# Layer 0 attention: the causal mask as an add on DVE instead of matmuls on PE

## The chip, the core and the metric

The kernel runs on one core of one Trainium2 chip. The metric is the device time of one execution in microseconds, the median of several runs. PE is the matrix engine (TensorE), DVE the vector engine, ACT the scalar engine, POOL is GpSimd, and SP issues DMAs.

## The reference

Two transformer layers with adaptive layer norm over x of shape (16, 256, 128): batches of 256 tokens with 128 channels. Layer 0 is a causal attention with 16 heads of 8 channels and relative position embeddings, then a mixture of 8 experts; layer 1 is a sparse attention and another mixture of experts. The change touches layer 0's attention alone:

```python
q, k, v = jnp.split(x @ Wattn + battn, 3, axis=-1)        # then (b, 16 heads, t, 8)
rel = jnp.tril(idx[:, None] - idx[None, :])
rk, rv = embk[rel], embv[rel]
att = jnp.einsum('bhtd,bhsd->bhts', q, k) * scale + jnp.einsum('bhtd,tsd->bhts', q, rk)
causal = idx[None, :] <= idx[:, None]
att = jax.nn.softmax(jnp.where(causal[None, None], att, -jnp.inf), axis=-1)
y = jnp.einsum('bhts,bhsd->bhtd', att, v) + jnp.einsum('bhts,tsd->bhtd', att, rv)
return y @ Wproj + bproj
```

## The kernel before

The program runs in phases, one behind the other: an opening phase (`open_phase`: loads, the first layer norm, q, k and v, and constant tables), layer 0's attention (`rel_attention_phase`), layer 0's experts, layer 1's attention, layer 1's experts. Within a phase each engine has its own list of instructions in a fixed order, written out in the code, and semaphores hold an instruction until what it needs is there.

In `rel_attention_phase` a batch of 256 queries is worked in four **rounds** of 64 queries (`m` counts rounds over all 16 batches, 64 in all; `j = m % 4` is the round in its batch). A round has two blocks of 32 queries, `s = 0` and `s = 1`. It sees the keys up to its last query, `n = keys(m)` = 64, 128, 192 or 256 of them. Its scores lie in four PSUM banks, `ps_s` (one for each group of four heads), the first block's `n` columns and then the second's. A partition of a bank is one of 4 tiles of 8 queries, 4 heads and 8 queries. `ps_s` exists once, so all rounds share it.

The score matmuls of a round (`scores`) are, in this order: q times k (L797, four matmuls for each block, one for each group of 32 rows; the first block over `n - 32` keys, the second over `n`); the causal mask (L800, four bf16 matmuls of the 0/1 matrix `query_rows` with the table `future`, which holds a large negative number at keys behind the query and 0 elsewhere, over the last 64 columns of both blocks); and the relative positions (L809, 32 matmuls). The last one raises `score`.

DVE then runs `shift(m)`: it waits for `score`, takes the maximum of each row (L922), and writes the scores minus the maximum to `prob` (L925), which raises `subbed`. PE waits for `subbed` before it scores round m + 1. ACT takes the exponential (L963), which raises `expd`. Behind `shift(m)` DVE sums the rows of the round before (L931), and in a batch's first round it normalises an earlier batch (L940, L942) and inverts the row sums (L935).

Between `scores(m)` and `scores(m + 1)` PE does work of earlier rounds: it transposes `prob` (`turn`, L824), multiplies with the relative values (`rel_values`, L836) and with v (`values`, L850), spreads the denominators (L857), folds (L866) and projects (L872); which of these come in which round is written out in the loop over `STEPS`. ACT copies the transposed tiles out of PSUM (L970), POOL masks, folds and prepares the next batch's q.

The tables of the mask are made in the opening phase: POOL numbers rows and keys (L357, L358) and makes `query_rows` (L391 to L396), DVE makes `future` (L594 to L596).

Of the kernel before, what the change touches and what calls it, by code (L numbers as in the profile page):

```python
# [10 lines left out]
ALU = mybir.AluOpType  # L11
# [3 lines left out]
I32 = mybir.dt.int32  # L15
U32 = mybir.dt.uint32
BF16 = mybir.dt.bfloat16

P = 128
B, T, C, H = 16, 256, 128, 16  # L20
# [3 lines left out]
CH = 512  # L24
# [7 lines left out]
TB = 8  # L32
# [5 lines left out]
def view(ap, offset, dims):  # L38

    return bass.AP(ap.tensor, ap.offset + offset, [list(ap.ap[0])] + dims)  # L40
# [172 lines left out]
GROUPS = H // 4  # L213
QUADRANT = 4 * HD
BLOCK = 4 * TB
NB = T // BLOCK
PAIR = 2 * BLOCK
# [30 lines left out]
def open_phase(nc, d, k, a):  # L248

    with ExitStack() as ctx:  # L250
# [95 lines left out]
        def _(pool):  # L346
            step = Chain(pool, pool_step)
# [27 lines left out]
            m = a.head_rows[:, :, :]  # L375
# [16 lines left out]
            for p in range(4):  # L392
                q = a.query_ones[QUADRANT * p:QUADRANT * (p + 1), :, :, :]
                step(pool.affine_select(out=q, in_=q, compare_op=ALU.not_equal, fill=1.0, base=0,
                                        pattern=[[-TB, 4], [0, 4], [-1, TB]], channel_multiplier=1))
            step(pool.tensor_copy(a.query_rows[:, :], view(a.query_ones[:, 0, 0, :], 0, [[1, P]])))  # L396

            step(pool.memset(a.own_rows[:, :], 1.0))
            own = view(a.own_rows[:, :], 0, [[4, 4], [1, 4]])
# [5 lines left out]
            m = view(a.fold[:, 0, :], 0, [[5 * HD, 4], [1, HD]])  # L405
# [148 lines left out]
        def _(dve):  # L554
# [36 lines left out]
                                  view(bv[:, :], 0, [[0, 4], [1, C]]), ALU.add).then_inc(v_copied, 1)  # L591

            dve.wait_ge(iota_ready, 1)
            step(dve.tensor_scalar(a.row_part[:, :], a.row_no[:, :], BLOCK - 1, None, ALU.bitwise_and))  # L594
            step(dve.tensor_copy(a.row_t[:, :], a.row_part[:, :]))
            step(dve.tensor_scalar(a.future[:, :, :], a.key_no[:, :, :], a.row_t[:, 0:1], NEG, ALU.is_gt, ALU.mult))  # L596
            dve.wait_ge(exp_ready, 1)
            def silu(l):
# [42 lines left out]
def rel_attention_phase(nc, k, a):  # L641

    with ExitStack() as ctx:
# [3 lines left out]
        def sem(n):  # L647
            return phase_semaphore(nc, k, n)
# [17 lines left out]
        turned, copied, rel_done, rel_copied, rel_masked = (sem(n) for n in ("turned", "copied", "rel_done", "rel_copied", "rel_masked"))  # L666
        inv_copied, y_ready, projd, gated, added = (sem(n) for n in ("inv_copied", "y_ready", "projd", "gated", "added"))
        summed, inv_ready, inv_spread, inv_turned = (sem(n) for n in ("summed", "inv_ready", "inv_spread", "inv_turned"))
        folded = sem("folded")
        block = ctx.enter_context(nc.Block())  # L670
        PAIRS = NP * B
        STEPS = PAIRS + NP + 1
# [43 lines left out]
        def rows(p):  # L716

            return slice(QUADRANT * p, QUADRANT * (p + 1))

        def split(ap, m):  # L720

            n = keys(m)
            return view(ap, 0, [[2 * T, GROUPS], [n, 2], [1, n]])
# [62 lines left out]
        def _(pe):  # L786
            def scores(m):
                b, j = place(m)
                n = keys(m)
                if j == 0:  # L790
                    pe.wait_ge(a.diag_ready, b + 1)
                    pe.wait_ge(a.rel_ready, b + 1)
                wait(pe, subbed, m)
                for s in range(2):
                    for p in range(GROUPS):
                        seen = n - BLOCK * (1 - s)
                        pe.matmul(ps_s[:, p, s * n:s * n + seen], a.q_diag[rows(p), b % 2, 2 * j + s, :],  # L797
                                  a.kT[rows(p), b * T:b * T + seen], start=s == 0, stop=False, skip_group_check=True)
                for p in range(GROUPS):
                    pe.matmul(view(ps_s[:, p, :], n - PAIR, [[n, 2], [1, PAIR]]), a.query_rows[rows(p), :], a.future[rows(p), :, :],  # L800
                              start=False, stop=False, skip_group_check=True)
                for s in range(2):
                    for hp in range(2):
                        for i in range(4):
                            for z in range(2):
                                tile = 4 * (2 * j + s) + i
                                near = slice(max(0, TB * tile - NREL), TB * (tile + 1))
                                at = T + TB * z - TB * tile
                                x = pe.matmul(ps_s[rows(i), 2 * z + hp, s * n + near.start:s * n + near.stop],  # L809
                                              a.q_rel[64 * z:64 * (z + 1), b % 2, tile, hp, :],  # L810
                                              a.e_rel[64 * z:64 * (z + 1), at + near.start:at + near.stop], start=False, stop=True,
                                              skip_group_check=True)
                x.then_inc(score, 1)
# [103 lines left out]
        @block.vector  # L917
        def _(dve):
            def shift(m):
                n = keys(m)  # L920
                dve.wait_ge(score, m + 1)
                dve.tensor_reduce(neg_max[:, m % 2, :, :], split(ps_s[:, 0, :], m), AX.X, ALU.max, negate=True).then_inc(maxed, 1)  # L922
                dve.wait_ge(maxed, m + 1)
                wait(dve, turned, turns(m - 1) if m >= 2 else 0)
                dve.tensor_tensor(split(prob[:, m % 2, 0, :], m), split(ps_s[:, 0, :], m),  # L925
                                  view(neg_max[:, m % 2, :, :], 0, [[2, GROUPS], [1, 2], [0, n]]), ALU.add).then_inc(subbed, 1)

            def row_sums(m):
                b, j = place(m)
                dve.wait_ge(expd, m + 1)  # L930
                dve.tensor_reduce(row_sum[:, b % 2, :, 2 * j:2 * j + 2], split(prob[:, m % 2, 0, :], m), AX.X, ALU.add).then_inc(summed, 1)  # L931

            def invert(b):
                dve.wait_ge(summed, NP * (b + 1))
                dve.reciprocal(row_inv[:, b % 2, :, :], row_sum[:, b % 2, :, :]).then_inc(inv_ready, 1)  # L935

            def normalize(b):
                dve.wait_ge(folded, 2 * (b + 1))
                dve.wait_ge(inv_turned, b + 1)
                dve.tensor_copy(inv_y[:, :], ps_y[:, 1, :]).then_inc(inv_copied, 1)  # L940
                dve.wait_ge(inv_copied, b + 1)
                dve.tensor_tensor(y_T[:, b % 2, :], ps_y[:, 0, :], inv_y[:, :], ALU.mult).then_inc(y_ready, 1)  # L942

            for m in range(STEPS):
                b, j = place(m)
                if exists(m):
                    shift(m)
                if m == 0:
                    dve.memset(probT[P // 2:P, 0, :, 0:2, :], 0.0)
                    dve.memset(probT[P // 2:P, 2, :, 0:2, :], 0.0).then_inc(low_clear, 1)  # L950
                if j == 0 and b >= 2:
                    normalize(b - 2)
                if exists(m - 1):
                    row_sums(m - 1)
                if j == 0 and 1 <= b <= B:
                    invert(b - 1)
# [1407 lines left out]
def layer0_attention(nc, d, k):  # L2364
    with ExitStack() as ctx:
        def sb(n, s, dt=F32):
            return ctx.enter_context(nc.sbuf_tensor(n, s, dt))
# [7 lines left out]
        a.head_mask, a.t_mask = sb("head_mask", [P, 4]), sb("t_mask", [P, TB])  # L2375
        a.head_rows, a.own_query = sb("head_rows", [P, 4, HD]), sb("own_query", [P, 4, TB])
        a.fold, a.own_rows = sb("fold", [P, 4, QUADRANT]), sb("own_rows", [P, 4 * 4])
        a.row_no, a.row_part, a.row_t = sb("row_no", [P, 1], I32), sb("row_part", [P, 1], I32), sb("row_t", [P, 1])
        a.key_no, a.future = sb("key_no", [P, 2, PAIR]), sb("future", [P, 2, PAIR], BF16)
        a.query_ones, a.query_rows = sb("query_ones", [P, 4, 4, TB]), sb("query_rows", [P, P], BF16)  # L2380
        a.q_spread = sb("q_spread", [P, 2, 2 * 4, T])
        a.q_diag = sb("q_diag", [P, 2, NB, P])
# [39 lines left out]
```

## Time and profile before

| | |
|---|---|
| median of 3 timed runs | 1296.57 us (1292.76 to 1300.36) |
| the profiled execution | 1283.02 us, span 1281.3 us |
| mean granted clock of PE | 0.929 of full speed |
| busy: PE, DVE, ACT, POOL | 1048.9, 813.7, 710.8, 673.7 us |
| first score matmul of layer 0's attention | at 49.08 us |
| last round's score matmuls begin | at 419.36 us |

The span runs from the first to the last instruction; the execution's own time has what lies around it as well. The rows further down come from this one profiled execution. An engine's line says when an instruction started and how long it took; what stands in brackets is how long the engine had been idle before it and whose result ended that. PEld is PE's weight load, which overlaps its matmuls.

### The profile page before, as it was taken

What the parts mean: (1) busy time and instruction counts of PE and PEld (TensorE: products, weight loads), DVE (VectorE), ACT (ScalarE), POOL (GpSimd) and SP (SyncE); (2) the same over time, 40 slices, a digit from 0 to 9 for tenths busy, and PEclk for the clock granted to TensorE, in tenths of its full rate; (3) what the DMA queues carried; (4) which work ended last, traced back from release to release, by engine and by line L of the source; (5) the groups of instructions that cost most, each with busy time, mean ns of one, the idle gap of its engine ahead of it and who ended that gap; (6) DMA issues with size and microseconds to landing.
All of it is one profiled execution on the core that took longest, in us unless ns stands there. A gap on an engine that the chain in (4) does not pass through costs nothing. (4 is left out here: it accounts for less than half of the span.)

```text
span 1281.3 us, 40257 instructions
## 1 busy us (share of the span) xinstructions
PE 1048.9 (82%) x16287; PEld 827.8 (65%) x16287; DVE 813.7 (64%) x1610; ACT 710.8 (55%) x1559; POOL 673.7 (53%) x695
## 2 busy tenths in 40 slices
PE   7699999999999766677887596999964599999873
PEld 5477777777777655566766353555543588888762
DVE  6777787787787568100000485999967646767665
ACT  6455565565565455343344573677754566666544
POOL 7656776876777400577776102232310158887750
PEclk9889999999999976899999697999988799999997
DMA  5522222222220030555557500000032156565657
GB/s 150 147 46 45 53 45 50 48 48 51 45 45 5 3 83 1 152 166 152 151 151 185 142 1 2 6 6 6 6 50 69 53 166 186 174 192 173 186 155 201
DMA packets 171640, 115.17 MB, mean 90 GB/s; under 512 B 58144, under 2 KB 149632, under 8 KB 171328
## 3 DMA queue, kind: packets, MB, share of 16 engines
q1 hardware_dynamic: 162368, 93.97, 29.5%
q0 software_dynamic: 9088, 18.63, 4.9%
q8 instruction: 130, 2.13, 0.7%
q14 instruction: 54, 0.44, 0.1%
HBM read 93.78 MB, written 17.71 MB: 87 GB/s over the span
## 5 line engine op out<-in xcount | busy, mean ns | idle before, releaser
L2027 ACT ACTIVATE act_x_m<-ps_h_x_m,fc_bias_x_m 128x256 f32<-128x256 f32 (+1 forms) x480 | 186.0, 449 | 159.8 <-PE ps_h_x_m L1985 151.0
L1985 PE MATMUL ps_h_x_m<-x_T_x_m,fc_x_m 128*128 128x256 f32 (+1 forms) x960 | 207.0, 367 | 4.8 <-issue 1.9
L2135 POOL DMA_INDIRECT x_rows_x_m<-h_dram,token_m x142 | 139.8, 984 | 107.7 <-POOLq L1692 68.2
L970 ACT ACTIVATE probT<-ps_t 128x512 f32<-128x512 f32 (+1 forms) x208 | 118.7, 594 | 135.8 <-PE ps_t L824 134.6
L1985 PEld LDWEIGHTS ps_h_x_m<-x_T_x_m,fc_x_m 128*128 128x128 f32 x960 | 168.7, 198 | 24.6 <-issue 4.3
L2145 POOL DMA_INDIRECT y_dram<-y_x_m,dest_m x142 | 141.0, 993 | 63.7 <-issue 37.6
L746 POOL TENSOR_TENSOR rel_y<-rel_raw,own_rows 128x1024 f32<-128x1024 f32 x64 | 130.6, 2041 | 40.1 <-ACT rel_raw L978 40.1
L2004 PE MATMUL ps_o_x_m<-proj_x_m,act_x_m 128*128 128x128 f32 x1136 | 143.5, 279 | 4.7 <-DVE act_x_m L2049 4.7
L922 DVE TENSOR_REDUCE neg_max<-ps_s 128x8 f32<-128x512 f32 (+1 forms) x64 | 95.4, 1490 | 80.7 <-PE ps_s L809 80.7
L2004 PEld LDWEIGHTS ps_o_x_m<-proj_x_m,act_x_m 128*128 128x128 f32 x1136 | 135.7, 195 | 5.7 <-DVE act_x_m L2049 5.5
L2071 DVE TENSOR_TENSOR y_x_m<-ps_o_x_m,out_rows_m 128x256 f32<-128x256 f32 (+1 forms) x40 | 15.8, 394 | 174.9 <-PE ps_o_x_m L2004 174.9
L824 PE MATMUL ps_t<-ident,prob 128*128 128x128 f32 x640 | 96.8, 287 | 7.7 <-ACT prob L963 7.3
L925 DVE TENSOR_TENSOR prob<-ps_s,neg_max 128x512 f32<-128x512 f32 (+1 forms) x64 | 95.4, 1491 | 2.2
L931 DVE TENSOR_REDUCE row_sum<-prob 128x8 f32<-128x512 f32 (+1 forms) x64 | 94.4, 1474 | 0.0
L963 ACT ACTIVATE prob<-prob 128x512 f32<-128x512 f32 (+1 forms) x64 | 81.4, 1272 | 22.3 <-DVE prob L925 22.3
L824 PEld LDWEIGHTS ps_t<-ident,prob 128*128 128x128 f32 x640 | 69.7, 143 | 25.1 <-issue 11.2
L1994 PE MATMUL ps_x_x_m<-ident,x_rows_x_m 128*128 128x128 f32 x142 | 32.7, 303 | 64.2 <-DMA x_rows_x_m<-h_dram,token_m 63.9
L809 PE MATMUL ps_s<-e_rel,q_rel 64*32 64x136 f32 (+13 forms) x4096 | 72.5, 257 | 4.3 <-issue 4.2
L243 POOL TENSOR_TENSOR q_rel<-q_spread,t_mask 128x2048 f32<-128x2048 f32 x16 | 73.2, 4575 | 4.9 <-DMA q_spread<-q_dram 4.9
L1537 ACT ACTIVATE probT<-ps_t 128x512 f32<-128x512 f32 (+1 forms) x96 | 53.7, 593 | 39.4 <-PE ps_t L1434 38.5
L1994 PEld LDWEIGHTS ps_x_x_m<-ident,x_rows_x_m 128*128 128x128 f32 x142 | 17.0, 144 | 85.0 <-DMA x_rows_x_m<-h_dram,token_m 82.7
L758 POOL TENSOR_TENSOR inv_diag<-row_inv,own_query 128x1024 f32<-128x1024 f32 x16 | 30.6, 1914 | 75.9 <-DVE row_inv L935 75.9
(312 smaller groups left out, 2066.4 us busy)
## 6 DMA issues: line engine op xcount, KB each, us to landing
q_spread<-q_dram SPq DMA_DIRECT2D x256, 64.0 KB
fc_x_m<-L_ffn_c_fc SPq DMA_DIRECT2D x40, 256.0 KB
proj_x_m<-L_ffn_c_proj SPq DMA_DIRECT2D x40, 256.0 KB
fc_x_m<-L_ffn_Wi SPq DMA_DIRECT2D x40, 256.0 KB
fc_x_m<-L_ffn_Wg SPq DMA_DIRECT2D x40, 256.0 KB
proj_x_m<-L_ffn_Wo SPq DMA_DIRECT2D x40, 256.0 KB
got_m<-y_dram SPq DMA_DIRECT2D x32, 256.0 KB, 5.0
h_dram<-h_rows_m SPq DMA_DIRECT2D x16, 256.0 KB, 2.3
```

What stands on the lines that cost most here:

```text
L746: pool.tensor_tensor(view(rel_y[:, u % 3, 4 * (m % 2), 0, :], 0, [[16, 4 * H], [4, 4], [1, 4]]), view(rel_raw[:, m % 3, :], 0, [[4, 4 * H] ...
L824: x = pe.transpose(ps_t[:, t % 2, p * P:(p + 1) * P], prob[:, m % 2, p, u * P:(u + 1) * P], k.ident[:, :])
L922: dve.tensor_reduce(neg_max[:, m % 2, :, :], split(ps_s[:, 0, :], m), AX.X, ALU.max, negate=True).then_inc(maxed, 1)
L925: dve.tensor_tensor(split(prob[:, m % 2, 0, :], m), split(ps_s[:, 0, :], m), view(neg_max[:, m % 2, :, :], 0, [[2, GROUPS], [1, 2], [0, n] ...
L931: dve.tensor_reduce(row_sum[:, b % 2, :, 2 * j:2 * j + 2], split(prob[:, m % 2, 0, :], m), AX.X, ALU.add).then_inc(summed, 1)
L963: act.activation(p_, p_, ACT.Exp).then_inc(expd, 1)
L970: act.activation(probT[to:to + n, store(m, ch), :, (2 * j + s) % 4, :], ps_t[row:row + n, t % 2, :].rearrange("p (g c) -> p g c", g=GROUPS ...
L1985: m = pe.matmul(ps_h[:, l, g, f % 2, 0:w], fc[:, slot, l, f * P:(f + 1) * P], x_T[:, slot % 2, 0:w], start=True, stop=True)
L2004: m = pe.matmul(ps_o[:, s % 2, h * P:(h + 1) * P], act1[:, s % 2, f, h * P:(h + 1) * P], proj[:, s, f, :], start=f == 0, stop=f == FK - 1)
L2027: m = act.activation(out[:, slot % 2, f, 0:w], ps_h[:, l, g, f % 2, 0:w], ACT.Tanh if l else ACT.Gelu, scale=0.5 if l else 1.0, bias=fc_bi ...
L2135: pool.indirect_dma_start(out=x_rows[:, slot, h, :], out_offset=None, in_=k.h_dram, in_offset=bass.IndirectOffsetOnAxis(ap=r.token[:, c:c ...
L2145: pool.indirect_dma_start(out=k.y_dram, out_offset=bass.IndirectOffsetOnAxis(ap=r.dest[:, c:c + 1], axis=0), in_=y[:, slot, h, :], in_offs ...
```

## The change

The four mask matmuls of a round are left out, and with them `query_rows`. The first block's q times k goes over all `n` keys. DVE adds `future`, now float32 and with rows that stand for the queries of `ps_s`'s partitions, to the last 64 columns of both blocks in all four banks, in place, ahead of the maximum, and waits for its own result (`future_out`). The rows of `future` are numbered in the opening phase with three more DVE instructions.

```diff
@@ open_phase, gpsimd
-            step(pool.tensor_copy(a.query_rows[:, :], view(a.query_ones[:, 0, 0, :], 0, [[1, P]])))
@@ open_phase, vector
-            step(dve.tensor_scalar(a.row_part[:, :], a.row_no[:, :], BLOCK - 1, None, ALU.bitwise_and))
-            step(dve.tensor_copy(a.row_t[:, :], a.row_part[:, :]))
+            step(dve.tensor_scalar(a.row_part[:, 0:1], a.row_no[:, :], TB - 1, None, ALU.bitwise_and))
+            step(dve.tensor_scalar(a.row_part[:, 1:2], a.row_no[:, :], 5, None, ALU.logical_shift_right))
+            step(dve.tensor_scalar(a.row_part[:, 1:2], a.row_part[:, 1:2], 3, None, ALU.logical_shift_left))
+            step(dve.tensor_tensor(a.row_part[:, 0:1], a.row_part[:, 0:1], a.row_part[:, 1:2], ALU.add))
+            step(dve.tensor_copy(a.row_t[:, :], a.row_part[:, 0:1]))
             step(dve.tensor_scalar(a.future[:, :, :], a.key_no[:, :, :], a.row_t[:, 0:1], NEG, ALU.is_gt, ALU.mult))
@@ rel_attention_phase, tensor, scores
                 for s in range(2):
                     for p in range(GROUPS):
-                        seen = n - BLOCK * (1 - s)
-                        pe.matmul(ps_s[:, p, s * n:s * n + seen], a.q_diag[rows(p), b % 2, 2 * j + s, :],
-                                  a.kT[rows(p), b * T:b * T + seen], start=s == 0, stop=False, skip_group_check=True)
-                for p in range(GROUPS):
-                    pe.matmul(view(ps_s[:, p, :], n - PAIR, [[n, 2], [1, PAIR]]), a.query_rows[rows(p), :], a.future[rows(p), :, :],
-                              start=False, stop=False, skip_group_check=True)
+                        pe.matmul(ps_s[:, p, s * n:(s + 1) * n], a.q_diag[rows(p), b % 2, 2 * j + s, :],
+                                  a.kT[rows(p), b * T:b * T + n], start=s == 0, stop=False, skip_group_check=True)
@@ rel_attention_phase, vector, shift
                 dve.wait_ge(score, m + 1)
+                edge = view(ps_s[:, 0, :], n - PAIR, [[CH, GROUPS], [n, 2], [1, PAIR]])
+                dve.tensor_tensor(edge, edge, view(a.future[:, :, :], 0, [[0, GROUPS], [PAIR, 2], [1, PAIR]]), ALU.add).then_inc(future_out, 1)
+                dve.wait_ge(future_out, m + 1)
                 dve.tensor_reduce(neg_max[:, m % 2, :, :], split(ps_s[:, 0, :], m), AX.X, ALU.max, negate=True).then_inc(maxed, 1)
```

PE's order at the start of round m = 1 (the second of batch 0; `kT` and `q_diag` are k and q, `e_rel` and `q_rel` the relative positions' operands, the numbers the output's shape). Before:

```order
L797 MATMUL ps_s<-kT,q_diag 128x96 [waits subbed]
L797 MATMUL ps_s<-kT,q_diag 128x96 x3
L797 MATMUL ps_s<-kT,q_diag 128x128 x4
L800 MATMUL ps_s<-future,query_rows 128x2x64 x4
L809 MATMUL ps_s<-e_rel,q_rel 32x72 x2
```

And with the change:

```order
L798 MATMUL ps_s<-kT,q_diag 128x128 [waits subbed]
L798 MATMUL ps_s<-kT,q_diag 128x128 x7
L807 MATMUL ps_s<-e_rel,q_rel 32x72 x2
L807 MATMUL ps_s<-e_rel,q_rel 32x80 x2
L807 MATMUL ps_s<-e_rel,q_rel 32x88 x2
```

The four mask matmuls are gone, and the first block's four go over 128 keys instead of 96; what the sequence waits for is the same.

DVE's order in rounds m = 1 and m = 2 (`neg_max` is the negated maximum, `prob` the shifted scores, `row_sum` the sums of the round before). Before:

```order
L922 TENSOR_REDUCE neg_max<-ps_s 128x8 [waits score]
L925 TENSOR_TENSOR prob<-ps_s,neg_max 128x4x256 [waits maxed]
L931 TENSOR_REDUCE row_sum<-prob 128x4x2 [waits expd]
L922 TENSOR_REDUCE neg_max<-ps_s 128x8 [waits score]
L925 TENSOR_TENSOR prob<-ps_s,neg_max 128x4x384 [waits turned,maxed]
```

And with the change:

```order
L921 TENSOR_TENSOR ps_s<-ps_s,future 128x4x2x64 [waits score]
L923 TENSOR_REDUCE neg_max<-ps_s 128x8 [waits future_out]
L926 TENSOR_TENSOR prob<-ps_s,neg_max 128x4x256 [waits maxed]
L932 TENSOR_REDUCE row_sum<-prob 128x4x2 [waits expd]
L921 TENSOR_TENSOR ps_s<-ps_s,future 128x4x2x64 [waits score]
L923 TENSOR_REDUCE neg_max<-ps_s 128x8 [waits future_out]
L926 TENSOR_TENSOR prob<-ps_s,neg_max 128x4x384 [waits turned,maxed]
```

The add stands between `score` and the maximum in every round, and the maximum now waits for the add instead of PE.

## Rows read from the trace of the kernel before

**Rows 1.** Spans and mean granted clock of the core.

```profile
core 0: 1281.3 us, clock 0.929
```

**Rows 2.** Busy time (count) by stretch: PE, PEld, DVE, ACT, POOL; clock; DMA share, GB/s.

```profile
49.00:70.70 21.70, 14.05 (x424) 10.75 (x425) 15.58 (x13) 10.51 (x17) 11.35 (x7) 0.83 0.41 118
70.70:403.80 333.10, 313.75 (x10330) 251.59 (x10331) 259.34 (x209) 195.96 (x308) 243.97 (x140) 0.99 0.25 45
...
800.00:945.00 145.00, 128.37 (x1182) 77.88 (x1180) 138.02 (x125) 103.17 (x186) 38.83 (x74) 0.99 0.08 5
```

**Rows 3.** Waits, 47 to 425 us: who for whom: us in total, times, longest.

```profile
DVE neg_max L922 <- PE ps_s L809: 80.7, 52, 3.2
...
PEld ps_s L809 <- issue: 17.2, 59, 1.5
...
PE ps_s L797 <- DVE prob L925: 11.7, 17, 2.6
```

**Rows 4.** Timeline, rounds 2, 3, 0, 1: start us, us, engine, instruction [idle before].

```profile
201.88 0.88 PE L797 MATMUL ps_s<-kT,q_diag 32*128 32x160 f32 x16
...
202.58 0.23 PE L800 MATMUL ps_s<-future,query_rows 32*128 32x128 bf16 x4
...
202.74 1.20 PE L809 MATMUL ps_s<-e_rel,q_rel 64*32 64x136 f32 x64
...
204.00 1.76 DVE L922 TENSOR_REDUCE neg_max<-ps_s 128x8 f32<-128x1536 f32 x1 [3.02 <-PE ps_s L809]
...
205.79 1.76 DVE L925 TENSOR_TENSOR prob<-ps_s,neg_max 128x1536 f32<-128x1536 f32 x1
...
207.61 1.09 PE L797 MATMUL ps_s<-kT,q_diag 32*128 32x224 f32 x16
...
212.27 2.29 DVE L925 TENSOR_TENSOR prob<-ps_s,neg_max 128x2048 f32<-128x2048 f32 x1
...
214.71 0.67 PE L797 MATMUL ps_s<-kT,q_diag 32*128 32x32 f32 x16 [0.32 <-DVE prob L925]
...
216.92 0.69 DVE L925 TENSOR_TENSOR prob<-ps_s,neg_max 128x512 f32<-128x512 f32 x1
...
220.07 0.73 PE L797 MATMUL ps_s<-kT,q_diag 32*128 32x96 f32 x16
...
221.89 1.22 DVE L922 TENSOR_REDUCE neg_max<-ps_s 128x8 f32<-128x1024 f32 x1 [0.91 <-PE ps_s L809]
...
223.15 1.22 DVE L925 TENSOR_TENSOR prob<-ps_s,neg_max 128x1024 f32<-128x1024 f32 x1
...
224.42 0.88 PE L797 MATMUL ps_s<-kT,q_diag 32*128 32x160 f32 x16
```

**Rows 5.** Timeline, the first and the last handover from DVE to PE.

```profile
51.54 0.69 DVE L925 TENSOR_TENSOR prob<-ps_s,neg_max 128x512 f32<-128x512 f32 x1
...
52.29 0.54 PE L797 MATMUL ps_s<-kT,q_diag 32*128 32x96 f32 x4 [1.51 <-DVE prob L925]
...
417.55 1.76 DVE L925 TENSOR_TENSOR prob<-ps_s,neg_max 128x1536 f32<-128x1536 f32 x1
...
419.36 0.47 PE L797 MATMUL ps_s<-kT,q_diag 32*128 32x224 f32 x4
```

**Rows 6.** Groups by form: count | busy us, mean ns | idle before us.

```profile
L925 DVE TENSOR_TENSOR prob<-ps_s,neg_max 128x512 f32<-128x512 f32 x14 | 9.7, 691 | 0.5
...
L797 PE MATMUL ps_s<-kT,q_diag 32*128 32x256 f32 x112 | 8.5, 374 | 0.0
...
L797 PE MATMUL ps_s<-kT,q_diag 32*128 32x192 f32 x112 | 7.1, 321 | 0.0
...
L1834 DVE TENSOR_TENSOR late_m<-late_m,last_m 128x512 f32<-128x512 f32 x1 | 0.7, 691 | 0.0
```

**Rows 7.** Timeline of the opening phase, DVE.

```profile
3.36 0.15 DVE L595 CAST row_t<-row_part 128x1 f32<-128x1 int32 x1
...
15.53 0.18 DVE L571 RECIPROCAL rstd<-std 128x4 f32<-128x4 f32 x1 [3.00 <-ACT std L505]
```

More of the change, by code:

```diff
@@ L668, in rel_attention_phase @@
         summed, inv_ready, inv_spread, inv_turned = (sem(n) for n in ("summed", "inv_ready", "inv_spread", "inv_turned"))
-        folded = sem("folded")
+        folded, future_out = sem("folded"), sem("future_out")
         block = ctx.enter_context(nc.Block())
@@ L2377, in layer0_attention @@
         a.fold, a.own_rows = sb("fold", [P, 4, QUADRANT]), sb("own_rows", [P, 4 * 4])
-        a.row_no, a.row_part, a.row_t = sb("row_no", [P, 1], I32), sb("row_part", [P, 1], I32), sb("row_t", [P, 1])
-        a.key_no, a.future = sb("key_no", [P, 2, PAIR]), sb("future", [P, 2, PAIR], BF16)
+        a.row_no, a.row_part, a.row_t = sb("row_no", [P, 1], I32), sb("row_part", [P, 2], I32), sb("row_t", [P, 1])
+        a.key_no, a.future = sb("key_no", [P, 2, PAIR]), sb("future", [P, 2, PAIR])
         a.query_ones, a.query_rows = sb("query_ones", [P, 4, 4, TB]), sb("query_rows", [P, P], BF16)
```

## The prediction

> **What bounds the kernel now.** I first read the span [rows 1] and the table of stretches [rows 2]: the change lives in layer 0's attention, whose steady part is the stretch 70.7 to 403.8 us. There PE is busy 313.75 of 333.1 us and DVE 259.34, so at a glance PE is the limit and DVE has room for more. The waits of the stage [rows 3] say the same in a misleading way: DVE waits 80.7 us in total for the score matmuls, PE's score matmuls wait only 11.7 us for DVE. What decides is the timeline of one batch [rows 4], because the score banks `ps_s` exist once. A round is a ring: PE scores (L797 to L809), DVE takes the maximum (L922) and subtracts it (L925), and only then may PE score the next round. Look in [rows 4] at how long after L925's end the next L797 starts. I count a batch's rounds from 0 to 3.
>
> - After round 1: L925 ends at 223.15 + 1.22 = 224.37, L797 starts at 224.42: 0.05 us.
> - After round 2: 205.79 + 1.76 = 207.55, then 207.61: 0.06 us.
> - After round 3: 212.27 + 2.29 = 214.56, then 214.71: 0.15 us.
> - After round 0: 216.92 + 0.69 = 217.61, then 220.07: 2.46 us.
>
> 0.05 us is also the gap where PE has nothing else at all to do, in the first handover of the stage (51.54 + 0.69 = 52.23, then 52.29, behind 1.51 us of idling), and in the last (417.55 + 1.76 = 419.31, then 419.36) [rows 5]. So in three rounds of four PE starts as soon as DVE lets it. That PE shows almost no idle time means that its other work happens to last just as long as DVE's; it isn't slack. Only round 0 has slack.
>
> **The change part by part.**
>
> *The add on DVE.* Each of the 64 rounds gets a TENSOR_TENSOR over 4 x 2 x 64 = 512 elements per partition, between the last score matmul and the maximum, with a wait on its own result behind it. No row shows DVE writing to PSUM. Nearest are adds over 512 elements: L925's reads PSUM and takes 691 ns, L1834's reads and writes SBUF alone and takes 691 ns too [rows 6]. Below, I see nothing that would make an add of 512 elements shorter. Above, I take twice that, 1.38 us, if reading and writing the same bank took turns. I take 0.69, since in these rows it makes no difference where an operand lies. The wait costs what the same kind of wait costs between L922 and L925, 204.00 + 1.76 = 205.76 to 205.79, 0.03 us [rows 4]. Together 0.72 us in a round. Queued behind it on DVE are the maximum, the subtraction and the row sums of the round before; ACT's exponential and PE's next scores wait for the subtraction.
>
> The Trainium skill (VectorE: DVE Perf Modes, the section on the TRN2 errata) gives a higher fixed part for a PSUM source than for an SBUF one, 120 against 58 cycles; an estimate from that table is 632 cycles or 0.66 us for this add, and by it the sum below would be about 1.4 us smaller. The rows don't agree that the source matters: 691 ns from either memory [rows 6].
>
> *The mask matmuls leave PE.* Four bf16 matmuls of 128 columns go from each round. They hold the score sequence from 202.58 to 202.74, 0.16 us [rows 4]. But the last L797 matmul ends at 201.88 + 0.88 = 202.76, the last L800 at 202.58 + 0.23 = 202.81, and the first L809, which uses another tile shape (64 rows by 32 columns instead of 32 by 128), starts at 202.74, 0.07 us before the older shape has ended. I expect L809 to keep that distance to whatever comes last: without L800 it moves up 0.05 us, not 0.16. *The first block's longer matmuls* give that back: 32 more columns. L797 takes 374 ns at 256 columns and 321 at 192 [rows 6], 0.83 ns a column, and a float32 matmul runs as two records (112 of them for the 56 calls of 14 rounds), so 2 x 32 x 0.83 = 0.053 us. Net for PE: 0. Bounds: a gain of 0.16 - 0.05 = 0.11 us a round, and a loss of 0.05 if the shape change costs more behind float32.
>
> *The sum.* 63 handovers from DVE to PE lie in the stage. A handover with no slack pays 0.72 us, one with slack pays what is left. Counted over the trace in the manner of [rows 4], from the first to the last pair [rows 5]:
> - after round 0: 15 of 16 have 1.97 us of slack or more and pay nothing; batch 0's pays fully;
> - after round 1: 13 pay fully, one pays 0.21, two nothing;
> - after round 2: 10 fully, five pay 2.07 together, one nothing;
> - after round 3: 14 fully, one 0.53.
>
> 38 x 0.72 = 27.4, plus 2.8 for the seven in part, plus 0.72 for the last round, whose exponential PE only waits for: **30.9 us**.
>
> *What round 0 hides.* There PE's other work ends 2.46 us after L925, and covers the 0.72. DVE's own cover is thinner: normalising, the long row sum and the reciprocal run behind L925, and DVE then idles 0.91 us before the next maximum [rows 4]. With the add, 0.19 remains. If that were gone too, each of 15 batches would pay up to 0.72, 10.8 us more; I see no reason.
>
> *Setup.* DVE makes the mask's row number with three more instructions at the start, each some 0.15 + 0.03 us by the row of a present one, about 0.55 us; POOL loses one copy. DVE waits 3.00 us for ACT later in the opening [rows 7], so I count 0, with 0.55 as the upper bound. Nothing else moves: the loads of `q_spread` and the POOL work are paced by rounds and get more time.
>
> The profiled execution took 1283.02 us (span 1281.3), 13.55 below the median of the timed runs, 1296.57. The sum gives 1313.9 for such an execution, and **1327.5 us** for a median.
>
> **The rivals.**
>
> *DVE has room, PE is relieved: faster.* In the stretch DVE idles 73.8 us, and 64 x 0.72 = 46 would fit. If PE's other work, not the subtraction, ended last before the scores, the add would be free and PE would gain up to 0.11 us in 48 rounds, 5.3 us: 1291. It needs slack of more than 0.72 us after rounds 1 to 3; three handovers of 47 have that. Against it stand the 0.05 to 0.15 us of [rows 4]. Chance 0.03. *No difference*: the same with two thirds of the sum covered and PE's 5.3 us gained, 30.9 / 3 - 5.3 = +5 us: 1302. Chance 0.04.
>
> *PE's stumbles are swallowed.* PE waits 17.2 us in 59 pieces before L809 for nothing the profile shows [rows 3], and similar pieces elsewhere lengthen rounds. If those outside the handovers' count hide in the new waits, and PE saves its 0.11 us (5 us), half the sum is left: +13 to +20, about 1313. Chance 0.08.
>
> *The add is slow.* At 1.38 us with 0.03, 38 handovers pay 0.69 more and those in part nearly as much: 30.9 + 45 x 0.69 = +62, and some of round 0 appears: 1359. Between 0.85 and that, chance 0.07.
>
> *The clock falls.* PE gets about 31 us more of idling in the stretch. In the first rounds, where PE was busy 14.05 of 21.70 us, the granted clock was 0.83 of full speed, so some of that ran at the lower level, 1.2 GHz, instead of 2.4; in the steady stretch it was 0.99 [rows 2]. At 0.83, the 313.75 us of PE work would be 313.75 x 0.99 / 0.83 = 374, so the stretch grows by 41 us with every wait gone and by 72 with the new waits on top: about 1350. Against it: busy would be 313.75 of 364, 0.86, and the stretch 800 to 945, with 128.37 of 145.00, 0.89, was granted 0.99 [rows 2]. Chance 0.04. The Trainium skill (TensorE: Matmul & The Clock Gate, Part 1) says that the throttled state is the default and activity releases it; by that rule added waits speak against the change, and the trace agrees as far as the first rounds go.
>
> **How the numbers follow.** The forecast has 0.74: add of 0.69 to 0.85 us, PE between 0.05 lost and 0.11 gained. Its ends are 30.9 - 5 = +26 and 30.9 + 45 x 0.16 = +38; the runs of one kernel spread by 4 us to either side of their median (1292.76 to 1300.36). Reaching a little into the neighbours, +17.5 to +43.5: 1314 to 1340, holding about 0.82. About 0.5%, 6.5 us, is what a measurement of this kernel can tell from no change. Faster 0.03, same 0.04, slower 0.93: all of the forecast, the slow add, the fallen clock and the swallowed stumbles.
>
> **What would show it.** Right: the add at 0.69 us, its start 0.04 to 0.07 us behind the last score matmul, L925's successor 0.05 to 0.15 us ahead of the next scores after rounds 1 to 3, visible PE waits for it of some 25 to 30 us more, the score sequence as long as before, the stage about 31 us longer and every other stage unchanged. Wrong: rounds 1 to 3 as long as now (4.35, 5.73 and 7.10 us between starts of L797) although the add stands in each; a duration far from 0.69; or a clock under 0.95 in the steady stretch.

## The result, and the profile after

The changed kernel takes 1322.86 us (median of 10 runs, 1320.36 to 1326.96), the one before 1293.75 us (10 runs, 1286.57 to 1300.36): ratio 1.0224, interval 1.0199 to 1.025, so **29.1 us slower**. The forecast was 30.9 us more, 1327.5 us in a range of 1314 to 1340. Of the 4.6 us between forecast and median, 2.8 come from before's own median, 1296.57 in the runs shown ahead and 1293.75 here. All ratios here and below leave out runs more than 1.5% over the fastest of their kernel, which are two of the six runs of the first kernel of experiment 4 (1343.95 and 1345.71 us) and none elsewhere.

The profiled execution of the changed kernel took 1326.97 us; span and clock, to be held against [rows 1]:

```profile
core 0: 1325.2 us, clock 0.913
```

That is 44 us above before's profiled one, some 15 us more than the timed runs show, and most of this excess lies ahead of the steady rounds. The first scores start at 55.3 us in the one profile and at 49.1 in the other, and the first batch lasts 27.8 us in the one and 21.6 in the other; two kernels below that keep before's opening and mask (the swap alone, and the spare load behind the subtraction) start at 54.9 and 56.6 and need 25.4 and 23.8 us for that batch. Batches 1 to 15 are a clean base: 348.6 us before, 349.2 to 351.9 in three experiments that add nothing to the ring, 377.2 in this profile and 377.7 in a second one of the same kernel. That rise of 28.6 us makes up nearly all of the 29.1 of the timed runs.

The table of stretches, columns as in [rows 2]: first rounds, steady stretch (31.2 us longer here, as the stage ends later), and a stretch 40 us later than the one of the expert phase shown there:

```profile
49.00:70.70 21.70, 10.88 (x256) 8.34 (x260) 8.68 (x11) 4.45 (x7) 12.36 (x6) 0.50 0.63 150
70.70:435.00 364.30, 320.15 (x10070) 256.97 (x10063) 300.29 (x266) 199.48 (x310) 241.34 (x136) 0.96 0.24 43
...
840.00:985.00 145.00, 128.18 (x1180) 78.15 (x1180) 139.21 (x125) 104.38 (x188) 39.34 (x74) 0.98 0.08 5
```

DVE is busy 0.82 of the steady stretch instead of 0.78, PE 0.88 instead of 0.94. The granted clock, 0.99 before, is 0.96: a small difference to which the experiments come back. The stretch far behind is as it was.

Timeline of rounds 0 to 3 of one batch, as in [rows 4]:

```profile
236.12 0.67 PE L798 MATMUL ps_s<-kT,q_diag 32*128 32x64 f32 x16 [1.05 <-DVE prob L926]
...
237.55 0.70 DVE L921 TENSOR_TENSOR ps_s<-ps_s,future 128x512 f32<-128x512 f32 x1
...
237.97 1.62 PE L822 MATMUL ps_t<-ident,prob 128*128 128x128 f32 x8 [0.46 <-ACT prob L964]
...
243.02 0.73 PE L798 MATMUL ps_s<-kT,q_diag 32*128 32x128 f32 x16
...
246.77 1.22 DVE L926 TENSOR_TENSOR prob<-ps_s,neg_max 128x1024 f32<-128x1024 f32 x1
...
248.05 1.12 PE L798 MATMUL ps_s<-kT,q_diag 32*128 32x192 f32 x16 [0.61 <-DVE prob L926]
...
249.10 1.20 PE L807 MATMUL ps_s<-e_rel,q_rel 64*32 64x136 f32 x64
...
250.36 0.70 DVE L921 TENSOR_TENSOR ps_s<-ps_s,future 128x512 f32<-128x512 f32 x1 [1.77 <-PE ps_s L807]
...
251.10 1.76 DVE L923 TENSOR_REDUCE neg_max<-ps_s 128x8 f32<-128x1536 f32 x1
...
252.89 1.76 DVE L926 TENSOR_TENSOR prob<-ps_s,neg_max 128x1536 f32<-128x1536 f32 x1
...
254.70 1.15 PE L798 MATMUL ps_s<-kT,q_diag 32*128 32x256 f32 x16 [0.77 <-DVE prob L926]
...
260.10 2.29 DVE L926 TENSOR_TENSOR prob<-ps_s,neg_max 128x2048 f32<-128x2048 f32 x1
...
262.54 0.67 PE L798 MATMUL ps_s<-kT,q_diag 32*128 32x64 f32 x16 [1.05 <-DVE prob L926]
```

The ring reads as forecast. The add starts 0.06 us behind the last score matmul (249.10 + 1.20 = 250.30, then 250.36), takes 0.70, and the maximum follows 0.04 behind it. From L926's end to the next scores are 0.06 us after round 1 (247.99, 248.05), 0.05 after round 2, 0.15 after round 3, as before. What was hidden behind PE's other work now shows as a wait: PE stands 0.61, 0.77 and 1.05 us for L926, where [rows 4] has nothing, nothing and 0.32. From one start of L798 to the next are 5.03, 6.65 and 7.84 us after rounds 1 to 3; in an undisturbed batch 5.03, 6.47 and 7.84, against 4.35, 5.73 and 7.10.

The waits of the stage, as in [rows 3]:

```profile
DVE ps_s L921 <- PE ps_s L807: 79.0, 49, 11.5
PE ps_s L798 <- DVE prob L926: 43.5, 47, 3.2
...
PEld ps_s L807 <- issue: 10.6, 36, 0.7
```

PE's visible waits for DVE grew from 11.7 us in 17 pieces to 43.5 in 47, by 31.8. The third row is the one that the prediction had set aside: PE's pauses before the second score form, for nothing the profile shows, fell from 17.2 us in 59 to 10.6 in 36 (experiment 2 tells how much of this is the add's). In round 2 the median score sequence, from the first L797 to the end of the last L809, went from 2.24 us to 2.06, the shortest there was before.

### The profile page after: what moved, and what is told of

It is laid out like the page before. It is cut to its first block and busy times, and to the rows that moved or that the text cites. A ratio compares the mean times of both kernels' runs of the same rounds, so it can differ in the third digit from the quotient of the medians.

```text
span 1325.2 us, 39811 instructions
## 1 busy us (share of the span) xinstructions
PE 1060.7 (80%) x16031; PEld 838.8 (63%) x16031; DVE 855.2 (65%) x1677; ACT 713.6 (54%) x1559; POOL 673.6 (51%) x694
## 5 line engine op out<-in xcount | busy, mean ns | idle before, releaser
L971 ACT ACTIVATE probT<-ps_t 128x512 f32<-128x512 f32 (+1 forms) x208 | 119.5, 594 | 143.9 <-PE ps_t L822 142.7
L822 PE MATMUL ps_t<-ident,prob 128*128 128x128 f32 x640 | 102.5, 299 | 9.8 <-ACT prob L964 9.8
L798 PE MATMUL ps_s<-kT,q_diag 32*128 32x256 f32 (+3 forms) x1024 | 58.0, 341 | 53.7 <-DVE prob L926 43.5
L926 DVE TENSOR_TENSOR prob<-ps_s,neg_max 128x512 f32<-128x512 f32 (+1 forms) x64 | 95.4, 1491 | 2.2
L921 DVE TENSOR_TENSOR ps_s<-ps_s,future 128x512 f32<-128x512 f32 x64 | 44.8, 699 | 79.0 <-PE ps_s L807 79.0
L822 PEld LDWEIGHTS ps_t<-ident,prob 128*128 128x128 f32 x640 | 74.1, 150 | 27.9 <-ACT prob L964 12.5
L798 PEld LDWEIGHTS ps_s<-kT,q_diag 32*128 32x128 f32 x1024 | 41.0, 191 | 69.9 <-issue 36.9
```

Of the source, the lines that this page charges most:

```text
L798: pe.matmul(ps_s[:, p, s * n:(s + 1) * n], a.q_diag[rows(p), b % 2, 2 * j + s, :], a.kT[rows(p), b * T:b * T + n], start=s == 0, stop=Fals ...
L822: x = pe.transpose(ps_t[:, t % 2, p * P:(p + 1) * P], prob[:, m % 2, p, u * P:(u + 1) * P], k.ident[:, :])
L971: act.activation(probT[to:to + n, store(m, ch), :, (2 * j + s) % 4, :], ps_t[row:row + n, t % 2, :].rearrange("p (g c) -> p g c", g=GROUPS ...
```

## The experiments

All ratios are to the kernel before, in runs on the same chip.

**1. The same load at two places.** Both kernels are the one before with a useless reduction of 512 elements on DVE and a wait for it: once between the score wait and the maximum, once behind the subtraction.

```
 dve.wait_ge(score, m + 1)
+dve.tensor_reduce(spare[:, :], view(a.kT[:, 0:CH], 0, [[PAIR, 8], [1, PAIR]]), AX.X, ALU.add).then_inc(spare_out, 1)
+dve.wait_ge(spare_out, m + 1)
 dve.tensor_reduce(neg_max ...     # rest cut
```

> The kernel before with its mask matmuls, and in each round one more DVE instruction as long as the add but without any use: the sum over 512 keys' elements of kT in SBUF (one SBUF input, nobody reads the result), with a wait on itself, between the score matmuls and the maximum. Theory (place): the same as the changed kernel, 26 to 33 us over the kernel before, rounds 1 to 3 at 5.08, 6.47 and 7.84 us. Rival (the 29 us come from something particular to the add: writing PSUM, the float32 table, the longer first block): less than 20 us.

> The same useless instruction with the same wait, put behind the subtraction and ahead of the row sums; PE and ACT do not wait for it. It has one SBUF input, so unlike the moved add it should last 0.69 us beside POOL too. Theory (place): rounds 1 to 3 start as before (4.35, 5.73, 7.10 us); DVE runs out of room only in round 0, where normalising, the long row sum and the reciprocal come 1.4 us later and the 0.91 us of DVE idle time is used up, so 0.5 to 1 us a batch: 5 to 15 us over the kernel before. Rival (DVE's load): as slow as the same instruction in the ring, 26 us and more.

Measured: 1.0243 (1.021 to 1.0277) in the ring, 1.0041 (1.0015 to 1.0067) behind it, so 31 and 5 us for the same instruction, both as expected. Rounds 1 to 3 of batches 1 to 15 took 264.2 us in the kernel before, 285.2 with the load in the ring and 261.5 with it behind. Timeline of the first, round 2 (6.45 us from start to start instead of 5.73):

```profile
273.48 0.88 PE L798 MATMUL ps_s<-kT,q_diag 32*128 32x160 f32 x16 [0.66 <-DVE prob L928]
...
275.61 0.69 DVE L923 TENSOR_REDUCE spare<-kT 128x8 f32<-128x512 f32 x1 [1.59 <-PE ps_s L810]
276.33 1.76 DVE L925 TENSOR_REDUCE neg_max<-ps_s 128x8 f32<-128x1536 f32 x1
...
278.12 1.76 DVE L928 TENSOR_TENSOR prob<-ps_s,neg_max 128x1536 f32<-128x1536 f32 x1
...
279.93 1.09 PE L798 MATMUL ps_s<-kT,q_diag 32*128 32x224 f32 x16 [0.75 <-DVE prob L928]
```

And of the second, rounds 2, 3 and 0:

```profile
261.11 1.76 DVE L926 TENSOR_TENSOR prob<-ps_s,neg_max 128x1536 f32<-128x1536 f32 x1
...
262.90 0.69 DVE L929 TENSOR_REDUCE spare<-kT 128x8 f32<-128x512 f32 x1
...
263.09 1.09 PE L798 MATMUL ps_s<-kT,q_diag 32*128 32x224 f32 x16
...
270.09 0.69 DVE L929 TENSOR_REDUCE spare<-kT 128x8 f32<-128x512 f32 x1
...
270.20 0.67 PE L798 MATMUL ps_s<-kT,q_diag 32*128 32x32 f32 x16 [0.32 <-DVE prob L926]
...
275.57 0.70 PE L873 MATMUL ps_y<-y_T,wproj 128*128 128x256 f32 x2 [0.37 <-DVE y_T L946]
...
276.20 0.73 PE L798 MATMUL ps_s<-kT,q_diag 32*128 32x96 f32 x16
```

Behind the subtraction PE scores while DVE does the spare work (263.09 lies inside 262.90 to 263.59). Its 5 us sit after round 0, 5.37 us before and 276.20 - 270.20 = 6.00 here. DVE, late by its spare work, normalises later there, and PE's projection (L873) stands 0.37 us for that, where it stood for nothing before. This shows that the place decides, not DVE's load. The first kernel keeps the mask on PE and adds nothing to PSUM, yet is as slow as the change: nothing in the price is peculiar to a mask or to a write into the score banks.

**2. The parts.** The changed kernel without the add (the three lines from `edge` on gone, so that nothing masks the scores):

> The changed kernel without the add: no causal mask at all in layer 0's attention (that part of the computation is left out), the first block still over all its keys, the mask matmuls still gone. Theory (the cost is the add's place in the ring of PE scores, maximum and subtraction; leaving the mask matmuls out frees PE next to nothing because the longer first block gives it back): rounds 1 to 3 at their old 4.35, 5.73 and 7.10 us between starts of the score matmuls to within 0.1, round 0 unchanged, time 0 to 4 us under the kernel before (ratio 0.997 to 1.000). Rival (the mask matmuls held PE for 0.16 us a round, 0.11 net): 5 to 7 us under it (0.995).

Measured: 0.9996 (0.9968 to 1.0023). PE's lighter load is worth nothing that can be measured; the 5.3 us of the first rival (0.996) lie outside the interval. The score sequence shrank by 0.06 us in rounds 0 and 1 (1.45 to 1.39, 1.78 to 1.72) and not in rounds 2 and 3 (best 2.06 before and after; 2.28 and 2.27), as the balance of L800 and the wider first block said. The waits before the second score form, here and in the kernel of experiment 1 with the load in the ring:

```profile
PEld ps_s L807 <- issue: 15.7, 40, 2.2
```

```profile
PEld ps_s L810 <- issue: 13.0, 53, 1.3
```

Leaving out the mask matmuls takes the pauses from 59 to 40 and hardly shortens their sum (17.2 to 15.7 us); a wait in the ring with the mask matmuls kept shortens the sum (13.0) and hardly their number. So the add's share in the fall to 10.6 us is the time, not the count.

The kernel before, its mask matmuls kept, with the add (from a float table of its own) as well:

```
 dve.wait_ge(score, m + 1)
+edge = view(ps_s[:, 0, :], n - PAIR, [[CH, GROUPS], [n, 2], [1, PAIR]])
+dve.tensor_tensor(edge, edge, view(a.future2[:, :, :], ...), ALU.add).then_inc(future_out, 1)
+dve.wait_ge(future_out, m + 1)
```

> The kernel before, mask matmuls and short first block kept, with the add put in front of the maximum as well (the mask is applied twice). Theory: as slow as the changed kernel, 29 us over the kernel before (26 to 33), because PE's side of the change is worth nothing. Rival (PE was relieved by the change, and the add costs more than the 29 us seen): slower than the changed kernel by 5 us or more, 34 us and up.

Measured: 1.0276 (1.0232 to 1.0321), 30 to 41 us. Its ring has the changed kernel's times, 5.08, 6.47 and 7.84 us, and in the profiles its batches 1 to 15 take 375.5 us, no more than the 377.2 of the change. Its middle, 36 us, lies with the rival all the same, so whether it is 5 us slower than the change can't be told from these runs.

The changed kernel with the add made twice:

```
-dve.tensor_tensor(edge, edge, ..., ALU.add).then_inc(future_out, 1)
-dve.wait_ge(future_out, m + 1)
+for i in range(2):
+    dve.tensor_tensor(edge, edge, ..., ALU.add).then_inc(future_out, 1)
+    dve.wait_ge(future_out, 2 * m + i + 1)
```

> The changed kernel with the add made twice, each with its wait (the mask counts double; the result is the same). Theory (each microsecond put between scores and subtraction is paid in full wherever PE has no slack, 47 handovers of 63, and round 0's slack begins to run out): another 0.73 us in each of rounds 1 to 3, 33 to 42 us on top of the changed kernel, 62 to 72 over the kernel before. Rival (most of the 29 us is something else that comes once: the clock, the opening phase): another 15 to 25 us on top.

Measured: 1.0554 (1.0512 to 1.0596), 72 us, some 42 more than one add, the upper end of what was expected. Its ring grows by the same step again, to 5.79, 7.20 and 8.57 us (+0.76, +0.73, +0.73), and a round 0 at full clock takes 5.79 instead of 5.37, as PE's projection now stands for DVE there (0.16 us). Its profiled execution, 1349.86 us, is 11.6 below its own median, so the profile explains only part of the 42.

**3. The clock in round 0.** The second run of the unchanged changed kernel and two runs of one edit belong together. The edit gives PE three useless matmuls (the identity times 256 keys), into a bank that is free then, behind the folds of round 3, where PE would otherwise stand:

```
+if exists(m - 2):
+    pe.wait_ge(rel_copied, m - 1)
+    for i in range(3):
+        pe.matmul(ps_r[:, T:2 * T], k.ident[:, :], a.kT[:, 0:T], start=i == 0, stop=i == 2, skip_group_check=True)
```

> The changed kernel with three matmuls whose result nobody reads (identity times 256 keys, into the unused half of the bank ps_r), put on PE behind the folds of a batch's fourth round, where PE idles 1.05 us before the next batch's scores; they wait for the last copy out of that bank. Theory of the clock (the granted clock falls to half for 3.4 us behind that idle time in every second batch, which makes round 0 there 1.5 us longer): the falls between 88 and 470 us go away, round 0 is back at 5.4 us in all batches, 8 to 12 us faster than the changed kernel, 17 to 21 over the kernel before. Rival (round 0 is longer because the add runs out DVE's cover there, whatever the clock): no faster than the changed kernel, 29 us over the kernel before or more.

> The changed kernel once more, unchanged, beside the other kernels of this job. Its first profile had its first scores at 55.3 us instead of 49.1 and eight falls of the clock in the stage. Theory: 27 to 31 us over the kernel before; rounds 1 to 3 again at 5.03, 6.47 and 7.84 us; the falls of the clock and the opening phase may differ from profile to profile, as they are no part of the ring.

> The changed kernel with the three unread matmuls ahead of a batch's first round, unchanged from the first time, now timed on the same chip as the changed kernel. If the falls of the clock cost the timed runs what they cost in the first profile, 7 to 12 us faster than the changed kernel here; if that profile had more of them than most runs have, 0 to 4 us.

Windows of the changed kernel over a round 0 whose clock fell and over one that kept it:

```profile
236.12:243.02 6.90, 6.44 (x162) 5.38 (x162) 6.76 (x8) 3.76 (x5) 0.82 (x1) 0.75 0.19 42
160.18:165.55 5.37, 4.90 (x162) 4.09 (x163) 5.27 (x7) 3.65 (x5) 0.84 (x1) 1.00 0.30 51
```

And of the kernel with the fill (its second run), over two rounds 0 and the steady stretch:

```profile
211.77:216.82 5.05, 4.96 (x163) 4.11 (x162) 4.66 (x7) 3.34 (x5) 0.46 (x1) 1.00 0.31 55
236.55:241.60 5.05, 4.96 (x163) 4.11 (x162) 4.66 (x7) 3.33 (x5) 0.47 (x1) 1.00 0.26 54
...
70.70:435.00 364.30, 336.11 (x10290) 266.94 (x10289) 305.41 (x270) 202.23 (x314) 244.93 (x140) 0.99 0.24 43
```

A mean of 0.75 over 6.90 us is 3.45 us at 1.2 GHz, and PE's same 162 matmuls need 6.44 us instead of 4.90. In the changed kernel eight of the fifteen rounds 0 of batches 1 to 15 have such a fall (6.40 to 6.93 us each), the others have none (5.36 to 5.98); the second profile has seven. In the kernel before one has, at the start of the stretch. What PE did before: it stood 1.05 us for L926, scored for 1.4 us, and stood 0.46 for the exponential (timeline above).

With the fill both waits are gone (no wait of PE over 0.2 us in a round 0 from the third batch on), all those rounds 0 are granted 1.00, and batches 1 to 15 take 369.2 and 369.5 us instead of 377.2 and 377.7, although the fill makes round 3 0.36 us longer (8.20; round 0 is 0.3 shorter, 5.05). So in the two profiles of each kernel the falls went with the waits.

The lengths of the waits don't say by themselves where the clock falls. The round 0 at 160.18 kept its clock behind the same two waits, and in the profile of the kernel with two adds PE stands longer there, with the clock at 1.00 from the fourth batch on:

```profile
160.18 0.67 PE L798 MATMUL ps_s<-kT,q_diag 32*128 32x64 f32 x16 [1.05 <-DVE prob L926]
...
162.04 1.09 PE L822 MATMUL ps_t<-ident,prob 128*128 128x128 f32 x8 [0.46 <-ACT prob L964]
```

```profile
300.33 0.67 PE L798 MATMUL ps_s<-kT,q_diag 32*128 32x64 f32 x16 [1.79 <-DVE prob L927]
...
302.18 1.09 PE L822 MATMUL ps_t<-ident,prob 128*128 128x128 f32 x8 [0.46 <-ACT prob L965]
```

```profile
112.40:483.20 370.80, 299.24 (x9824) 238.88 (x9813) 325.39 (x314) 190.74 (x300) 236.43 (x137) 1.00 0.21 37
```

What decides between two such rounds stays open. The 11.6 us by which that profile lies under its kernel's median are about what eight falls would cost (8 x 1.5 = 12), but no profile shows one of its longer runs.

In time the fill gave 1.0212 (1.0179 to 1.0246), 27 us over the kernel before where 17 to 21 were expected, and, beside 1.0256 (1.022 to 1.0292) for the changed kernel on the same chip, 1.0217 (1.0182 to 1.0251). The six runs of each on that chip differ by 5.0 us in the mean, with an interval of 0.9 to 9.2: a gain, of a size known only loosely and below the 8 us of the profiles. The Trainium skill (TensorE: Matmul & The Clock Gate, A second HAM failure mode: psum-queue depth-cycling) describes an engine that loses its clock by short, frequent waits between groups of matmuls that cycle through PSUM. The trace of the changed kernel agrees, with no wait longer than 1.06 us from the third batch on; the profile with two adds, whose waits are longer and whose clock stays, doesn't bear it out.

**4. Getting the add out of the ring.** If only the place counts, the same add behind the subtraction, on the shifted scores in SBUF, should cost little; ACT's exponential then waits for it.

```
 dve.wait_ge(score, m + 1)
-edge = view(ps_s[:, 0, :], ...)
-dve.tensor_tensor(edge, edge, ...); dve.wait_ge(future_out, m + 1)
 ...
+dve.wait_ge(subbed, m + 1)
+edge = view(prob[:, m % 2, 0, :], n - PAIR, [[2 * T, GROUPS], [n, 2], [1, PAIR]])
+dve.tensor_tensor(edge, edge, view(a.future[:, :, :], ...), ALU.add).then_inc(future_out, 1)
```

> The changed kernel with the same add moved behind the subtraction: it is made on prob in SBUF instead of in ps_s, the maximum runs over the unmasked scores, PE is let go by the subtraction as before, and ACT's exponential waits for the add. DVE does the same work as in the changed kernel. Theory (the add costs by its place in the ring, not by DVE's load): rounds 1 to 3 at their old 4.35, 5.73 and 7.10 us; PE pays only in round 0, where it waits for the exponential of a batch's last round, 0.7 us in 16 batches, 8 to 13 us over the kernel before; up to 24 if the longer wait lets the clock fall there too. Rival (DVE is simply too busy with 46 us more): rounds 1 to 3 longer by 0.7 us each and as slow as the changed kernel, 29 us.

Measured: 1.0214 (1.0171 to 1.0257), 28 us and no better than the change, where 8 to 13 were expected, or up to 24 with falls of the clock. The next kernel has this edit and one more: in round 0 PE takes the relative values of two rounds earlier ahead of the transposes that wait for the exponential (guards for the first and last rounds are cut here).

```
 if j == 0:
-    turn(m - 1, 0)
     rel_values(m - 2)
+    turn(m - 1, 0)
     turn(m - 1, 1)
```

> The changed kernel with both edits: the add behind the subtraction, and the relative values ahead of the transposes in a batch's first round, so that they cover the later exponential. Theory: the add hidden nearly everywhere, within 4 us of the kernel before (0.997 to 1.003), no fall of the clock between 88 and 430 us. Rival (DVE's load counts): 20 us or more over it.

Measured: 1.0175 (1.0138 to 1.0213), 23 us slower than before instead of within 4. The trace shows a cause that wasn't expected. Its moved adds, by line (shortest, median, longest in ns), and three of them in its timeline:

```profile
L926 DVE TENSOR_TENSOR prob<-prob,future x64: 691/964/2907, 59.5 to 461.1; 128x512 f32<-128x512 f32 x64
```

```profile
211.79 0.69 DVE L926 TENSOR_TENSOR prob<-prob,future 128x512 f32<-128x512 f32 x1
...
217.80 1.90 POOL L235 TENSOR_TENSOR q_diag<-qT,head_mask 128x1024 f32<-128x1024 f32 x1
218.23 2.02 DVE L926 TENSOR_TENSOR prob<-prob,future 128x512 f32<-128x512 f32 x1
...
222.10 4.59 POOL L243 TENSOR_TENSOR q_rel<-q_spread,t_mask 128x2048 f32<-128x2048 f32 x1
...
224.33 2.91 DVE L926 TENSOR_TENSOR prob<-prob,future 128x512 f32<-128x512 f32 x1
```

With POOL idle the add takes 0.69 us. Beside a POOL instruction it ends 0.55 us after that one: 217.80 + 1.90 = 219.70, then 220.25; 222.10 + 4.59 = 226.69, then 227.24. So it goes throughout: the 36 adds that start while a POOL instruction runs all end 0.55 us behind it, and the 28 others take 0.69 or 0.70. So these two kernels tested another thing than the place. The cost shows most in round 3: over batches 1 to 15 it grew by 10.8 us here, and by nothing with the spare reduction in the same place. The Trainium skill (SBUF — State Buffer, the section on two separate sides) states that a DVE operation with two SBUF inputs and a GpSimd operation that reads SBUF lock each other out of a shared pair of ports for a whole instruction; the trace agrees, and POOL's busy time, too, is longer here, 690.3 us instead of 673.6 in the changed kernel. The reduction of the first experiment, with one SBUF input, wasn't held up: 48 of its 64 behind the subtraction start while a POOL instruction runs, and the longest takes 0.69 us.

The swap alone, in the kernel before and in the changed one:

> The kernel before with one change of order on PE: in a batch's first round the relative values of the round before last (L836) come ahead of the transposes (L824), not between them, so that PE need not wait 0.4 us for the exponential of the last round. Theory (round 0 is bound by PE's own work, with 2.46 us of slack to DVE): round 0 shorter by 0.3 to 0.45 us, 5 to 7 us faster than the kernel before (0.995). Rival (what is gained there is lost at the project step or in the next handover): no difference.

> The changed kernel with only the order on PE changed (relative values ahead of the transposes in a batch's first round). Theory: rounds 1 to 3 as in the changed kernel (5.03, 6.47, 7.84 us); round 0 shorter by 0.4 us, 5 to 7 us faster than the changed kernel, 22 to 24 over the kernel before; the falls of the clock stay, since the 1.05 us that PE idles ahead of a batch's first scores stays. Rival: no difference from the changed kernel.

Measured: 1.0036 (1.0014 to 1.0058) in the kernel before, some 5 us slower where a gain of 5 to 7 was expected. An undisturbed round 0 went from 5.36 to 5.27 us only, as the two groups of transposes now come back to back and the second waits 0.34 us for ACT's copies, where PE had waited 0.41 for the exponential. But only six of the fifteen are undisturbed, against nine in the kernel before, and the fifteen together grew from 84.4 to 88.9 us, by pauses of PE of up to 1.71 us that the profile ascribes to nothing. Why these grew is open. In the changed kernel 1.0198 (1.0166 to 1.023): an undisturbed round 0 at 5.21, no difference from the change that these runs can tell, and, against what was expected, two falls of the clock in place of eight. The wait of 1.05 us stays there and the 0.46 behind it is gone, so the second wait seems to have its part in the falls. Nothing tried here beats the kernel before.

## Why the prediction was right, and where it wasn't

The sign and the place hold, and the experiment with one load at two places shows the cause: the ring through the single set of score banks. The size came out right in part by luck, as two terms erred in opposite directions. By the steps of the prediction:

- **The add**, taken at 0.69 + 0.03 us, bounds 0.69 and 1.38. The row below, by line as shown ahead, gives 0.70 for every one of the 64; with 0.03 to 0.04 behind it the rounds grew by 0.68, 0.74 and 0.74. Writing back into the PSUM banks costs 9 ns beside L925's 691, which writes SBUF. By the Trainium skill (VectorE: DVE Perf Modes, the section on the TRN2 errata) 0.66 had been estimated; the rows don't show the dearer PSUM source that this rests on.

```profile
L921 DVE TENSOR_TENSOR ps_s<-ps_s,future x64: 698/700/700, 57.4 to 462.7; 128x512 f32<-128x512 f32 x64
```

- **PE net 0**, bounds 0.11 gained and 0.05 lost: 0.06 gained at most, and nothing in time (0.9996).
- **Setup**, taken at 0 with 0.55 us as the bound: the bound came true. DVE's later wait for ACT in the opening, which was to hide it, is 3.03 us instead of 3.00, and what follows it starts at 16.11 us instead of 15.53. Openings differ by up to 8 us between profiles for other reasons.
- **After rounds 1 to 3**: this term was too large. The first batch's 2.16 us taken from it (9.57 + 9.27 + 10.6 less three handovers of 0.72), batches 1 to 15 should have grown by 27.3 us. They grew by 6.9, 3.5 and 9.1, together 19.5 (21.1 in the second profile). Their 44 handovers in full would be 31.7, and read round by round, DVE's part of these rounds, from the last score matmul to L926's end, did grow by 32.4 (157.5 to 189.9). But 6.5 came out of the slack between the subtraction and the next scores (10.5 to 4.0), for which the prediction allowed 4.4, and 6.3 out of the score sequences (96.1 to 89.8; 4.6 in the second profile), which it expected to stay as long as before. Of these 0.9 is round 1's lighter sequence; the rest are PE's pauses inside. The score sequences of these rounds take 94.9 to 96.7 us in the six profiles of kernels without an added wait in the ring and 88.5 to 93.6 in the eight with one. So the rival of the swallowed stumbles, given 0.08, is half true. Why the pauses shrink behind a wait was not tried.
- **After round 0**: this term was wrong. That 15 of 16 have slack and pay nothing holds for the add itself: a round 0 at full clock takes 5.37 us, as before. But batches 1 to 15 grew by 9.0 us there (7.9 in the second profile), since in about every second one the clock fell. The prediction had put the clock as a rival that takes all or nothing (0.83 throughout, 72 us, 0.04) and had not asked whether the new waits, unevenly spread, could fall together ahead of one round: they do, 1.05 and 0.46 us with 1.4 us of work between them. That the falls go when both waits go is shown; why only some of the rounds behind them fall isn't.

The two errors nearly cancel, 8 us too much and 9 too little; the total is nearer to the truth than its parts, and that is luck. PE's visible waits grew by 31.8 us where 25 to 30 were named, and the steady clock, 0.96, stayed just above the 0.95 named as the mark of a wrong forecast: the mark was set too coarse to see a loss of 9 us.

## What to carry to other kernels

An engine's idle time is no room for work if the idling stands between two halves of a ring over one buffer: look at what starts within 0.1 us of its last instruction, and put added work behind the point where the buffer is given back (here 5 us in place of 31). Work that moves off the busiest engine gains nothing while that engine waits in the same ring. Before moving an operation out of a ring, look at where its inputs will lie and at what runs beside it. And behind new waits on PE read the granted clock round by round: a mean of 0.96 hid falls that cost 9 us.

## What the runs showed of the hardware

- A DVE add with both inputs in SBUF, 0.69 us alone, took up to 2.91 us beside a POOL instruction and ended 0.55 us behind it (36 of 36), whereas the add with one input in PSUM took 0.70 throughout.
- PE's clock fell to 1.2 GHz for 3.4 us, again and again, in a stage where PE was busy 0.88 of the time, after waits of 1.05 and 0.46 us; each fall made a round of 5.37 us one of 6.9. Other rounds behind the same waits kept 1.00, and so did those behind 1.79 and 0.46 us in the kernel with two adds.
- Pauses of PE that the profile ascribes to nothing ("issue") took less time when PE was made to wait elsewhere: before the second score form 17.2 us, 15.7 without the mask matmuls, 13.0 with a wait in the ring, 10.6 with both.
